# Threshold search of a masked MLP: two-tensor small operations on VectorE become one-tensor operations per tile

## The diff under test

The pair of DVE operations on both tiles at once becomes two pairs, one for each tile. Before, the bit operation read cnt and wrote pat as 128 x 2, and the update of T was a scalar_tensor_tensor with two tensor inputs (pat and T). Now each is a tensor_scalar on one column: the only tensor input of the update is T's column, and pat's column and the trial's constant come in as pointer scalars, one value per partition. The bit of tile 0 no longer waits for ACT's count of tile 1. The semaphores p_ok and u_ok count up by two in a trial; DVE's next count of tile 0 needs only the update of its own tile. In `finish` three one-column operations with two tensor inputs become tensor_scalar operations too. The values computed are the same.

```diff
             def signs(k, i):
                 if i:
-                    act.wait_ge(u_ok, NBITS * k + i)
+                    act.wait_ge(u_ok, TPC * (NBITS * k + i))
                 else:
                     act.wait_ge(t0_ok, k + 1)
                     wait(act, hm_ok, 2 * (TPC * k - 1))
-                wait(act, p_ok, NBITS * k + i)
+                wait(act, p_ok, TPC * (NBITS * k + i))
...
             def search(k, i):
                 n = NBITS * k + i
-                wait(dve, u_ok, n)
+                wait(dve, u_ok, TPC * (n - 1) + 1)
...
                                         accum_out=cnt[:, 0:1]).then_inc(c0_ok, 1)
-                dve.wait_ge(c0_ok, n + 1)
-                dve.wait_ge(c1_ok, n + 1)
-                nc.vector.tensor_scalar(pat[:, :], cnt[:, :], 0.0, pow2[:, i:i + 1], ALU.is_ge, ALU.mult).then_inc(p_ok, 1)
-                dve.wait_ge(p_ok, n + 1)
-                nc.vector.scalar_tensor_tensor(out=T[:, :], in0=pat[:, :], scalar=nextb[:, i:i + 1], in1=T[:, :],
-                                               op0=ALU.bitwise_xor, op1=ALU.bitwise_xor).then_inc(u_ok, 1)
+                for t, counted in enumerate((c0_ok, c1_ok)):
+                    dve.wait_ge(counted, n + 1)
+                    nc.vector.tensor_scalar(pat[:, t:t + 1], cnt[:, t:t + 1], 0.0, pow2[:, i:i + 1], ALU.is_ge, ALU.mult
+                                            ).then_inc(p_ok, 1)
+                for t in range(TPC):
+                    dve.wait_ge(p_ok, TPC * n + t + 1)
+                    nc.vector.tensor_scalar(T[:, t:t + 1], T[:, t:t + 1], pat[:, t:t + 1], nextb[:, i:i + 1],
+                                            ALU.bitwise_xor, ALU.bitwise_xor).then_inc(u_ok, 1)
...
             def finish(k, n):
...
                 if n == 0:
-                    dve.wait_ge(u_ok, NBITS * (k + 1))
+                    dve.wait_ge(u_ok, TPC * NBITS * (k + 1))
...
                 elif t == 1 and m == 0:
-                    op = nc.vector.scalar_tensor_tensor(out=succ[:, :], in0=t1, scalar=2.0 ** -24 * (1 + 2.0 ** -10),
-                                                        in1=t1, op0=ALU.mult, op1=ALU.add)
+                    op = nc.vector.tensor_scalar(succ[:, :], t1, 2.0 ** -24 * (1 + 2.0 ** -10), t1, ALU.mult, ALU.add)
                 elif t == 1 and m == 1:
-                    op = nc.vector.tensor_tensor(step[:, :], succ[:, :], t1, ALU.subtract)
+                    op = nc.vector.tensor_scalar(step[:, :], succ[:, :], t1, None, ALU.subtract)
...
                 elif t == 1 and m == 4:
-                    op = nc.vector.scalar_tensor_tensor(out=thr[:, 1:2], in0=step[:, :], scalar=below[:, :], in1=t1,
-                                                        op0=ALU.mult, op1=ALU.add)
+                    op = nc.vector.tensor_scalar(thr[:, 1:2], step[:, :], below[:, :], t1, ALU.mult, ALU.add)
```

## The program it belongs to

```python
x = x + attention(layernorm(x), ...)
x = x + ffn(layernorm(x), gate, up, down)          # 512 -> 1792 -> 512, "f1"
x = x + masked(layernorm(x), w_gate, w_up, w_down) # 512 -> 1376 -> 512, "gates", "down"
x = x + ffn(layernorm(x), gate, up, down)          # "f2"

def masked(x, w_gate, w_up, w_down):
    s = silu(x @ w_gate.T)
    _, idx = top_k(-abs(s), 688)        # the 688 smallest magnitudes of 1376
    s = s.at[rows, idx].set(0.0)
    return (s * (x @ w_up.T)) @ w_down.T
```

## The kernel as it stood

| what | before |
|---|---|
| three runs, median (lowest to highest) | 1975.94 us (1972.41 to 1987.93) |
| profiled execution: its own time, span of its trace | 1980.81 us, 1979.0 us |
| PE busy | 1836.3 us (93%) |
| DVE busy | 1462.5 us (74%) |
| ACT busy | 1031.1 us (52%) |
| POOL busy | 760.7 us (38%) |
| granted clock of PE, mean share of full speed | 0.978 |

### One profiled run, no edit

One profiled execution on the slowest core, in us unless ns is written; L12 is line 12 of the kernel. 1 busy time (PEld: TensorE's weight loads), 2 busy tenths in 40 slices (PEclk: granted clock), 3 DMA queues, 4 the chain that ended last, 5 costly groups with the idle time before them and its releaser, 6 DMA issues.

```text
span 1979.0 us, 39339 instructions
## 1 busy us (share of the span) xinstructions
PE 1836.3 (93%) x14968; PEld 1122.2 (57%) x14968; DVE 1462.5 (74%) x2302; ACT 1031.1 (52%) x1888; POOL 760.7 (38%) x922
## 2 busy tenths in 40 slices
PE   7998888888889798999999998999999999989979
PEld 3443333333333476775775766666676766747746
DVE  6567688888873313997988988887889889969821
ACT  4234677777774123654654645636646546536411
POOL 4685656566772111223215224142151151322331
PEclk9998899999999898999999999999999999999989
DMA  7864544556434604006132331234232142071010
GB/s 237 233 198 139 153 120 126 141 140 182 142 110 118 207 1 126 12 12 188 36 125 50 81 125 41 90 81 143 68 105 73 40 133 73 12 201 33 12 40 12
DMA packets 217131, 205.68 MB, mean 104 GB/s; under 512 B 136400, under 2 KB 173264, under 8 KB 216992
## 3 DMA queue, kind: packets, MB, share of 16 engines
q1 hardware_dynamic: 210992, 187.77, 33.3%
q0 software_dynamic: 4272, 12.91, 2.0%
q10 hardware_dynamic: 1728, 3.15, 0.4%
HBM read 147.39 MB, written 33.62 MB: 91 GB/s over the span
## 4 chain that ended last, share of the span: by engine, by line
PE 51%; DVE 6%; issue 3%; POOL 3%; DMA 2%; ACT 1%; SPq 0%; DVEq 0%; ACTq 0%
PE ga L1507 12%; PE ub L1507 12%; PE acc L1517 12%; PE ga L1535 5%; PE ub L1535 5%; PE acc L1550 4%; DVE junk L1651 1%; DMA pp<-ax 1%; POOL ax L1469 1%; POOL pp L1463 1%; DVE kept L1701 1%; DVE h L1708 1%; POOL lohi L1453 1%; DMA ring<-wgu_scr 0%; DVE pat L1655 0%
## 5 line engine op out<-in xcount | busy, mean ns | idle before, releaser
L1453 POOL TENSOR_TENSOR lohi<-h,lohi 128x256 f16<-128x256 f32 x224 | 176.4, 788 | 737.8 <-ACT lohi L1598 737.6
L1587 ACT ACTIVATE kept<-ax,T 128x1376 f16<-128x1376 f32 x248 | 357.0, 1439 | 170.5 <-DVE T L1657 166.7
L1651 DVE TENSOR_SCALAR_CACHE_REDUCE junk<-ax,T 128x1376 f16<-128x1376 f32 x248 | 406.4, 1639 | 3.3
L1067 ACT ACTIVATE pr<-s 128x512 f32<-128x512 f32 (+2 forms) x640 | 320.2, 553 | 96.1 <-PE s L956 75.5
L649 DVE TENSOR_REDUCE mx<-s 128x2 f32<-128x1024 f32 (+2 forms) x300 | 319.9, 1113 | 65.3 <-PE s L628 34.7
L1507 PE MATMUL ga<-xT_f,w_gate 128*128 128x256 f16 x2688 | 332.8, 274 | 17.8 <-DVE h L1708 13.6
L1507 PE MATMUL ub<-xT_f,w_up 128*128 128x256 f16 x2688 | 332.6, 274 | 0.0
L1517 PE MATMUL acc<-w_down,lohi 128*128 128x512 f16 x1344 | 326.4, 379 | 3.9 <-POOL lohi L1453 3.9
L1507 PEld LDWEIGHTS ga<-xT_f,w_gate 128*128 128x128 f16 x2688 | 262.7, 98 | 95.0 <-DVE h L1708 21.3
L1507 PEld LDWEIGHTS ub<-xT_f,w_up 128*128 128x128 f16 x2688 | 264.3, 98 | 31.6
L1708 DVE SCALAR_TENSOR_TENSOR h<-ub,g 128x256 f32<-128x256 f32 x224 | 93.8, 419 | 155.0 <-ACT g L1593 154.0
(11 more groups left out here) (179 smaller groups left out, 2670.5 us busy)
## 6 DMA issues: line engine op xcount, KB each, us to landing
ring<-wgu_scr SPq DMA_DIRECT2D x64, 688.0 KB, 5.3
ring<-wd_scr SPq DMA_DIRECT2D x24, 768.0 KB, 6.1
wgu_scr<-tk_h POOLq DMA_DIRECT2D x32, 172.0 KB, 2.7
q_scr<-qk_h SPq DMA_DIRECT2D x16, 256.0 KB, 2.5
k_scr<-qk_h SPq DMA_DIRECT2D x16, 256.0 KB, 4.0
v_scr<-v_f SPq DMA_DIRECT2D x16, 256.0 KB, 5.1
Q<-q_scr SPq DMA_DIRECT2D x64, 64.0 KB, 2.1
K<-k_scr SPq DMA_DIRECT2D x64, 64.0 KB, 2.0
```

The source lines that it names most:

```text
L1067: nc.scalar.activation(pr[:, g % NPR, NP * t + p0:NP * t + p1, 0:w], scores, ACT.Exp, scale=SCALE).then_inc(e2_ok, 1)
L1453: nc.gpsimd.tensor_tensor(hT[j % 2][:, 1, :], h[j % 2][:, :], hT[j % 2][:, 0, :], ALU.subtract).then_inc(hl_ok, 1)
L1587: nc.scalar.activation(kept[0][:, :], ax[k % 2][:, 1, 0:I_TK], ACT.Sign, scale=-1.0, bias=TF[:, 1:2], accum_out=cnt[:, 1:2]).then_inc(c1_o ...
L1651: nc.vector.tensor_scalar(junk[:, :], ax[k % 2][:, 0, 0:I_TK], TF[:, 0:1], -float(KZERO), ALU.is_lt, ALU.add, accum_out=cnt[:, 0:1]).then_ ...
```

## Measured

New time over old: 0.9962, so close to no change.

The kernel after takes 1969.49 us (median of 20 runs, 1960.6 to 1976.86) against 1975.62 us before (20 runs, 1969.32 to 1987.93). The ratio is 0.9962, 95% interval 0.9947 to 0.9976: faster by 0.4%, 5 to 10 us.

What follows compares the result with a forecast made beforehand. The prediction took PE to bound the search, with DVE second. It took about 10 us of recovered PE waits off 1975.9 us, giving 1966 us, range 1954 to 1977 us.

Steps and rivals of the forecast that it cites:

- PE bounds the stretch and little can be had there: In the search, PE is busy 1048.9 of 1084 us, so 35 us is all that can be had.
- The excess of the two operations is waiting for POOL, 0.32 us a trial: In each trial, DVE's two changed operations wait on SBUF access against POOL's tensor_tensor: 0.32 us, 80 us over 248 trials.
- One-column operations with one tensor input show none of it: On DVE, one-column tensor_scalar operations don't wait for POOL: 150 ns mean in 16.
- The strongest way to the other side: Pointer-scalar operations wait for POOL too: 0.47 us more a trial, DVE 1050 us, about 2000 us; slower by over 1%: 0.06.
- The two added operations cost 0.15 us a trial, 37 us, and DVE is relieved by 43 us: In each trial, two added operations of some 220 ns overlap in part; DVE's net relief is about 80 - 37 = 43 us.
- About 10 of the 13.6 us of waits for h come back, and a few more behind: PE recovers about 10 of 13.6 us of waits for DVE's h, a few us from late masks, nothing elsewhere.
- DVE's net relief as the measure of what PE can win: DVE is relieved by about 43 us, 4% of the search; little of that lies on the path setting the end.

## Afterwards

### Why the prediction was right in its direction, and which terms were off

**The main cause.** The kernel got faster by 0.4% (1969.49 us against 1975.62 us) because the small operations that end each trial of the search no longer wait for POOL, above all the update of the thresholds for POOL's long operations. Before, the update read two tensors in SBUF and stood up to 1.40 us while POOL wrote a masked low part (1.49 us). Behind it ACT's and DVE's next counts came late, behind them the eviction h, and PE stood. Four such stands of 1.99, 1.76, 1.70 and 1.77 us (7.2 us) became 0.84, 0, 0.50 and 0 us (1.3 us). That is 5.9 of the 6.0 us by which PE's waits for h fell, from 13.6 to 7.6 us; those for lohi fell by 1.9 us more. With the update given two tensors again, three of the four came back (1.76, 1.70 and 1.76 us).

The timed runs place the gain in the trials, but the share of the update's waits in it rests on the traces. With the update given two tensors again the kernel took 1971.58 us (ratio 0.9974, 0.9959 to 0.9990), clearly less than before and not clearly more than after. While the search ran, PE was idle 35.1 us before, 28.4 us after, 32.3 us with the update given two tensors again, and 30.4 us with the bit operation on both tiles again: by these single traces the update's waits are worth 3.9 us of PE's idle time and the bit operation's 2.0 us, where two traces with the same trials differ by about 1 us.

**PE bounds the stretch and little can be had there.** Right. Of 1084 us of the search PE was busy 1048.9 us before and 1055.6 us after. The closing steps changed alone relieved DVE of 12 us and moved nothing that was measured (ratio 0.9996, 0.9979 to 1.0012; PE's waits for h and lohi 17.4 us against 17.5 us); the trials changed alone gave as much as the whole change (1969.39 us, 0.9966; waits of 9.7 us).

**The excess of the two operations is waiting for POOL, 0.32 us a trial.** Right. With POOL's most frequent operation cut short the two means fell from 428 and 339 ns to 291 and 289 ns, on untouched DVE instructions, and in the kernel before each of the 34 slow updates and 124 slow bit operations ended with an operation of POOL. From the end of a count to the end of T the mean was 0.84 us, and 0.52 us where nothing was waited for (1002.39 to 1002.91 us in the timeline before): 0.32 us again.

**One-column operations with one tensor input show none of it.** Right, and with pointer scalars too: none of 496 updates took over 275 ns and none of 496 bit operations over 216 ns. The strongest way to the other side, that pointer scalars wait as well and the time goes to 2000 us, did not come about. The Trainium skill, SBUF — State Buffer, section "Who interferes with whom", has it so: "A DVE instruction with at most one SBUF input, outside the 2-port perf modes, does not contend with GpSimd". The trace agrees: 199 bit operations and 76 updates of the kernel after lay wholly inside a tensor_tensor operation of POOL and took no longer than the others, 216 and 275 ns at most. For the two-column bit operation, the Trainium skill, Vector Engine (DVE) Microarchitecture Reference, section "5.1 Performance modes — why throughput varies by op and dtype", has tensor_scalar run in a mode in which both read ports address the same tensor, for source and destination in SBUF and an even outer dimension. The trace agrees, with up to 722 ns for 128 x 2. The same row also admits an odd dimension where source and destination match in size; one column, 216 ns at most, showed no wait here, and the measurement decides.

**The two added operations cost 0.15 us a trial, 37 us, and DVE is relieved by 43 us.** Mis-sized. A trial without waits went from 0.52 to 0.74 us, 0.22 us or 55 us in all. The relief in the search was 25 us by the trials (209.0 - 183.6 us from the ends of the counts to the ends of T), and 19 us by DVE's busy time when the search was changed alone. The update was counted at some 220 ns, with nothing for its second pointer scalar: its shortest time rose from 219 to 262 ns.

**About 10 of the 13.6 us of waits for h come back, and a few more behind.** Mis-sized: 6.0 us, and 1.9 us for lohi. Two stands of 2.6 and 1.7 us stayed as they were. Of masks that came late, PE's waits for the masked values fell by 1.9 us, but its waits for the weights of down rose by 2.5 us; in all 6.7 us of PE's idle time went in the search. The sum took off 10 us for everything, with nothing on top for the few us behind; this stood against 7 us in the span and 6 us in the medians. The 10 us were not worked out from any one stand of PE, so it is in part luck that they came near.

**DVE's net relief as the measure of what PE can win.** The prediction counted little of the 43 us as reaching the end, which is right, and had the way back to PE get shorter where a trial's work stood ahead of an eviction, which is what the stands show. But it took the excess as one sum of DVE time, and the gain doesn't follow that sum. With two uncontended operations added to each trial DVE was busy 1485.0 us, more than the 1462.5 us of before, and the kernel still took 1971.97 us (0.9971). With the bit operation waiting again as before (mean 456 ns, never over 730 ns) it took 1967.09 us (0.9940). In both PE's waits for h and lohi rose by 2.5 and 2.6 us over those of after, for 54.5 and 43.9 us more of DVE's time; with the update given two tensors again they rose by 5.0 us for 19.7 us. Most of the short waits and of the added work disappears in the room that DVE and ACT have behind PE. What PE feels most is a few long waits that fall where an eviction comes next.

**What stays open.** How much each part is worth in microseconds of the kernel's time. The six kernels that keep one or both parts of the trial's change have ratios of 0.9940 to 0.9974, and not in the order of PE's waits: the two lowest have more waits than the kernel after, and the update with two tensors lost 5 us of the 8 us of waits in the trace but only 2 us in the medians, with overlapping intervals. No run splits the trial by tile and leaves both of its waits in place, so what the split alone is worth is not shown, but for tile 0's freedom from ACT's count: ACT's count ended later than DVE's in only 3 of 248 trials before, by at most 0.16 us. No operation that meets POOL's 1.49 us operations was added alone, so the price of one long wait is read from the timeline and not from a timed run.

### What to carry to other kernels

Where a small VectorE operation shows a longest time far above its median, look in the timeline for the GpSimd operation that ends with it, and give the small operation one tensor input and one column; several fixed 0.2 us operations can be better than one that sometimes takes 1.4 us. Don't price such a change by the sum of busy time: follow the longest waits to the engine that bounds the stretch, and count only those that it feels. On engines that work in order, a late threshold also holds up what stands behind the count that needs it, as ACT's Silu and the eviction here (1.76 us of PE).

### What the runs showed of the hardware that was not expected

- A second pointer scalar is not free: one-column operations took 148 to 150 ns without one (L1678 and L1689 of before), 212 ns with one and 268 ns with two, as medians or means.
- The number of columns didn't matter for an operation with two tensors (one column waited up to 1525 ns); it did for one with a single tensor (two columns up to 722 ns, one column up to 216 ns).
- A small operation of 0.22 us waited to the end of POOL's operation (1213.96 us for DVE's update, 1213.95 us for POOL's masked low part), and it was DVE that paid: POOL's lohi took 788 ns on the mean before and 790 ns after.
